# Order of GpSimd's masks and bias splits in attention, and of the shared expert's products in the last expert stage

## The diff under test

In `attend`, `beside` is called before the mask of batch 2 and on, with `b - 2` in place of `b - 3`, and the addition for the second half of the rotated keys stands before the mask of batch 2. In `sparse_stage`, for the gated layer alone: the first shared down product stands after `shared_up(5)` in place of `shared_up(7)`, and VectorE's `begin(0)` after `gate(5)`; TensorE waits for both additions to X once, before the first `turn`, in place of before each of the first two expert down products; it also waits for 12 of the 16 scatters, and runs four products into `Y[1]` that nothing reads.

```diff
             def mask_keys(b):
+                if beside is not None and b >= 2:
+                    beside(pool, b - 2)
                 if b >= 2:
                     pool.wait_ge(m.scored, U0 + (b - 1) * NG)
...
             mask_keys(1)
             if turned:
                 inputs.add(pool, 0, 1)
-            mask_keys(2)
-            if turned:
                 inputs.add(pool, 1, 1)
-            for b in range(3, B):
-                if beside is not None:
-                    beside(pool, b - 3)
+            for b in range(2, B):
                 mask_keys(b)
...
                 if j >= 2:
                     pe.wait_ge(y_weighed.sem, y_weighed.at(j - 1))
-                elif gated:
-                    pe.wait_ge(begun.sem, begun.at(j + 1))
...
             if gated:
-                for u in range(UPS, 2 * FC):
+                for u in range(UPS, 6):
                     shared_up(u)
-                for half in range(2):
-                    shared_to_down(half)
+                shared_to_down(0)
+                for u in range(6, 2 * FC):
+                    shared_up(u)
+                shared_to_down(1)
+                pe.wait_ge(begun.sem, begun.at(2))
             else:
...
                 pe.wait_ge(begun.sem, begun.at(2))
-                pe.wait_ge(scattered.sem, scattered.at(16 * 12))
-            for i in range(0 if gated else 14):
+
+            pe.wait_ge(scattered.sem, scattered.at(16 * 12))
+            for i in range(4 if gated else 14):
                 nc.tensor.matmul(Y[1][:], m.identb[:], m.q_mask[:, 0:4 * S], start=True, stop=True)
             turn(0)
...
             if gated:
                 for u in range(2 * FC):
                     gate(u, shared_hid[u // FC][:, u % FC, :])
-                for half in range(2):
-                    begin(half, shared_down)
+                    if u == 5:
+                        begin(0, shared_down)
+                begin(1, shared_down)
```

## The computation

```python
x = x + _L0_xattn_ref(_layernorm(x), ctx_1024, mask, mask, W_q, W_kv, W_c)   # rotary, 16 heads of 8
...
def _L3_ffn_ref(x, ...):                      # 7 routed experts, top 2, DFF = 512
    out = _swiglu(flat, shared_gate, shared_up, shared_down)
    probs = softmax(flat @ router_w.T)
    top_vals, top_idx = top_k(probs, 2)       # top_vals normalised to sum 1
    for e in range(7):
        routed = routed + combine[:, e:e + 1] * _swiglu(flat, routed_gate[e], routed_up[e], routed_down[e])
    return (out + routed).reshape(orig_shape)
```

## Baseline

| quantity | value |
|---|---|
| median of 3 runs | 1315.62 us |
| profiled execution | 1314.59 us, span 1312.8 us |
| mean granted TensorE clock | 0.903 |
| TensorE matmul busy | 1040.6 us (79%) |
| VectorE busy | 844.3 us (64%) |
| ScalarE busy | 529.3 us (40%) |
| GpSimd busy | 569.0 us (43%) |
| GpSimd masks `KH_a<-KT_a` (L630) | 24 of 1060 ns mean |

### Profiler output for the unedited kernel

The page is one execution under the profiler, slowest core; times in us unless marked ns, Lnnn a source line. Parts: engine busy times, 40 slices in busy tenths (PEclk is TensorE's granted clock), DMA queues, the critical chain, the costliest instruction groups (busy, mean ns, idle before and its releaser), DMA issues. The chain is left out here.

```text
span 1312.8 us, 30114 instructions
## 1 busy us (share of the span) xinstructions
PE 1040.6 (79%) x12237; PEld 728.4 (55%) x12247; DVE 844.3 (64%) x1502; ACT 529.3 (40%) x1330; POOL 569.0 (43%) x384
## 2 busy tenths in 40 slices
PE   6638888888889999995475996897496989856895
PEld 2226676666674555553373565555394545523795
DVE  6459999999887764667133775587123868745243
ACT  2534444444434641651041561275062757412121
POOL 3389999999956332101463300211443111002332
PEclk9858999999899999998597996999598989978898
DMA  2188989899872000000761000000681000002792
GB/s 112 38 221 213 232 226 231 233 231 231 210 270 98 2 1 1 1 2 1 192 194 55 0 2 1 1 2 1 208 270 51 1 1 1 1 1 75 253 309 88
DMA packets 74377, 139.78 MB, mean 106 GB/s; under 512 B 8144, under 2 KB 28384, under 8 KB 73888
## 3 DMA queue, kind: packets, MB, share of 16 engines
q1 hardware_dynamic: 70272, 129.67, 34.8%
q0 software_dynamic: 3968, 8.18, 1.7%
HBM read 128.06 MB, written 14.82 MB: 109 GB/s over the span
## 5 line engine op out<-in xcount | busy, mean ns | idle before, releaser
L826 ACT ACTIVATE shifted_a<-scores,nmax_a 128x128 f32<-128x128 f32 x768 | 208.7, 389 | 80.7 <-DVE nmax_a L772 78.8
L1380 ACT ACTIVATE decay<-decay 128x1016 f32<-128x1016 f32 x128 | 123.9, 1002 | 151.3 <-PE decay L1266 151.2
L772 DVE TENSOR_REDUCE nmax_a<-scores 128x4 f32<-128x512 f32 x192 | 123.6, 686 | 74.8 <-PE scores L669 73.1
L362 POOL TENSOR_TENSOR rstd<-ve,neghalf 128x4 f32<-128x4 f32 x30 | 31.5, 1050 | 277.5 <-DVE ve L348 277.5
L1266 PE MATMUL decay<-delta,A_pairs 32*128 32x127 f32 x2048 | 83.8, 303 | 75.8 <-DVE small_pack L1424 35.1
L778 DVE COPY PTs_a<-PT 128x512 f32<-128x512 f32 x192 | 123.2, 682 | 2.7 <-PE PT L679 2.5
L1266 PEld LDWEIGHTS decay<-delta,A_pairs 32*128 32x128 f32 x2048 | 70.5, 203 | 96.0 <-DVE small_pack L1424 41.0
L1678 POOL DMA_INDIRECT results<-xs_s x76 | 72.9, 959 | 115.8 <-DVE xs_s L1848 109.0
L679 PE MATMUL PT<-mamba_pack,shifted_a 128*128 128x128 f32 x768 | 107.1, 281 | 4.9 <-DVE PTs_a L778 3.1
L679 PEld LDWEIGHTS PT<-mamba_pack,shifted_a 128*128 128x128 f32 x768 | 83.0, 142 | 33.1 <-issue 19.8
L1238 POOL TENSOR_TENSOR pos_bias<-pos_bias,B 128x1024 f32<-128x1024 f32 x36 | 84.8, 2379 | 0.0
(11 more groups left out here) (450 smaller groups left out, 2261.6 us busy)
## 6 DMA issues: line engine op xcount, KB each, us to landing
pos_bias<-du_rows SPq DMA_DIRECT2D x72, 256.0 KB, 5.1
small_pack<-L3f_w SPq DMA_DIRECT2D x15, 768.0 KB
XN<-du_rows SPq DMA_DIRECT2D x38, 256.0 KB, 4.8
XNT<-du_rows SPq DMA_DIRECT2D x38, 256.0 KB, 4.9
O<-du_rows SPq DMA_DIRECT2D x36, 256.0 KB, 4.8
masked_cos<-du_rows SPq DMA_DIRECT2D x36, 256.0 KB, 5.2
masked_sin<-du_rows SPq DMA_DIRECT2D x36, 256.0 KB, 5.0
small_pack<-L2f_w SPq DMA_DIRECT2D x15, 514.0 KB
```

Source lines behind the costliest of these rows:

```text
L772: nc.vector.tensor_reduce(nmax[:, u % 4, :], scores[u % 4], AX.X, ALU.min).then_inc(m.maxed, 1)
L826: t = nc.scalar.activation(shifted[u % 4][:, j, :], scores[u % 4][:, j, :], ACT.Exp, scale=-1.0, bias=nmax[:, u % 4, j:j + 1])
L1380: nc.scalar.activation(x, x, ACT.Exp).then_inc(decayed, 1)
```

## On the chip

Change in run time: +0.74%.

The changed kernel takes 1323.59 us, the median of 20 runs (1316.69 to 1338.94), against 1315.71 us for the kernel before (20 runs): a ratio of 1.0074, 95% interval 1.0051 to 1.0095, or about 9.7 us more (6.7 to 12.5). Ratios leave out executions more than 1.5% above the fastest of the same kernel, so they need not be the quotient of the medians. The profiled execution has a span of 1323.7 us where it was 1312.8 us.

What follows compares the result with a forecast made beforehand. It took an in-order, nearly full TensorE to be held directly by late masks in the first cross attention. 1315.6 + 2.6 (attention) + 0.3 (last expert stage) = 1318.5 us, range 1312.5 to 1322.5.

Steps and rivals of the forecast that it cites:

- late masks in the first cross attention: First cross attention: batch 2's mask comes 2.55 us late and batch 4's 2.64 us late, overlapping, for +2.6 us.
- +0.3 us for the last expert stage: Last expert stage: the net of 2.3 us of new costs and a gain bounded to some 2 us.
- costs of 2.3 us: Last expert stage: about 1.4 us waiting for gates plus about 0.9 us of warming products are new.
- a gain of 2 us: Last expert stage: longer products in between may cover some TensorE starvation, with the gain bounded to some 2 us.
- the lateness of batch 4: First cross attention: batch 4's mask, ready at 434.21 and wanted at about 431.57, is 2.64 us late, overlapping batch 2's delay.
- The second rotated attention: The other rotated attention: its second key half is already added before it needs the mask, so the cost is 0.
- the unlikely case: Attention: an idle TensorE falls to half clock and costs 3 us more, 1321.5 us; slower overall was given 0.35.
- the last down product's wait for its gates: Last expert stage: with the first shared down product moved ahead, the last waits about 1.4 us for the up products' gate.
- the warming products before the first turn: Last expert stage: four warming products now stand before the first turn and cost about 0.9 us.
- the wait for the addition to X: Last expert stage, before the first turn: 0.7 us, not new because it already stood before the copy behind it.
- TensorE's starvation: Second down product of the last expert stage: TensorE was starved and finished slowly, 28 matmuls in 6.74 us, up to 1235.37.
- The limit set on the gain: Last expert stage: sorted rows are asked for only when the scatter is done, bounding the gain to some 2 us.

## Looking back

### Why the prediction was wrong

The prediction gave 1318.5 us, 1312.5 to 1322.5, by +2.6 us for late masks in the first cross attention and +0.3 us for the last expert stage. Measured: 1323.59 us against 1315.71 us (ratio 1.0074, 1.0051 to 1.0095, or 9.7 us more). The main cause is the attention: with its part of the change alone the kernel took 1.0082 and, run again, 1.0063 of the time before (8 to 11 us). The last stage's part alone took 1.0028 (3.7 us). Two steps failed: the attention was priced at its wait alone, with nothing in the sum for the clock, and the last stage at costs of 2.3 us with a gain of 2 us against them.

**The late mask: right, and nearly right in size.** It was read that the mask of batch 2 would fall behind a 4.53 us bias subtraction on GpSimd and come 2.55 us after TensorE wants it, and that the lateness of batch 4 would not add to this. Three traces with the new order show TensorE waiting 2.00, 2.52 and 2.09 us at exactly that score, and for no other mask. With only the rotation's addition moved ahead of the mask, and the splits left in place, the wait was gone and the time 1.0013 (0.9983 to 1.0042). The second rotated attention, priced at nothing, took 40.0 to 40.1 us from first to last mask in every trace, with either order of the additions.

**The clock: named as the unlikely case, and left out of the sum.** The prediction had a half-clock stretch, brought by the idle wait, as "3 us more" beside the sum. From the first mask to the end of the following feed-forward, an execution with the old masks took 111.2 to 111.4 us in five traces and 108.0 us in one, which was the trace that the prediction rested on; three traces with the new order took 117.0 to 117.1 us, and one with the wait filled by useless products 115.6 us. The feed-forward alone tells what the clock costs there: 41.2 us at a granted clock of 1.00, 44.6 us at 0.92, with nothing in it changed. In the old order such a loss came once in these two stages, in the attention or behind it or half in each; in the new order it came in both. So the attention part costs 5.7 us by these traces (117.0 less 111.3): about 2.4 us of waiting and 3.3 us of clock. Its runs measured 8 to 11 us, with intervals down to 3.7 us; the traces do not locate the difference. From the norm ahead of this attention to the norm of the last expert stage four traces with the new order took 804.2 to 807.9 us, 806.4 on average, and six with the old one 797.9 to 806.2 us, 801.3 on average: 5.2 us apart.

Why the clock falls twice is open, and the mechanism that the prediction named is not shown. The fall ahead of the late mask is not the change's doing: in the changed kernel it begins at 409.9 us, 12 us before TensorE waits for the mask, just after TensorE waited 0.51 and 0.38 us for ScalarE, and it came at the same rows in a kernel whose attention was untouched (there at 410.7 us); the traces that keep the full clock have the same two waits. That it came in three traces of the new order is therefore chance as far as can be told. What goes with the new order is the fall in the feed-forward behind it: 44.6 us in all four such traces, where the old order, after the same fall in the attention, kept 41.2 us (two traces). Whether the later arrival brings it, or chance, no run here separates. With nine products run in place of most of the idle wait, a half clock came at 422 us all the same (1.0042, 1.0017 to 1.0068, which overlaps the 1.0063 without them). The Trainium skill's page "TensorE: Matmul & The Clock Gate", section "What's actually happening", says that the throttled state is the default and activity lifts it, and that the number of slow matmuls is "run-variable" for the same kernel. The trace agrees with the second: the same, unchanged attention took 42.2 us in three executions, 43.8 us in one and 45.4 us in one.

**The last stage: costs too small, and no gain against them.** The prediction charged 1.4 us for the last down product's wait for its gates and 0.9 us for the warming products before the first turn, took the wait for the addition to X as nothing new, and set some 2 us against these 2.3 us because longer products in between would cover TensorE's starvation. The order alone costs 1.7 us (from VectorE's last instruction for the slots to the first expert product 32.9 us in place of 31.2 us; 2.4 us against the 30.6 us average of five executions with the old stage, and 2.4 us by its own runs, 1.0018). What stands before the turn costs 1.7 us more (34.6 us with both): the wait for the addition is 1.01 us and not nothing. The gain of 2 us did not come. So the step was worth 3.4 to 4.1 us in place of 0.3.

The order's cost lies near the 1.4 us charged, but by luck. The wait for the gates is 1.41 us where signals are on time (with the scatter held back); in the changed kernel it is 8.44 us.

What was read as starvation of TensorE in the second down product was two things. From 1223.1 to 1228.6 us it had 1.28 us of work; the 28 matmuls in 6.74 us behind that ran without a gap, at a granted clock of 0.52, and were slow by the clock. What held the changed kernel's stage up was a third thing: in the later half of GpSimd's 16 scatters TensorE's completion signals come late. ScalarE still gets one on time 9.5 us into the scatter (1223.59 us), but the changed kernel's first down product ends by its record at 1227.12 us, and VectorE gets its signal at 1236.95 us. The scatter does it, not the weight loads: with the loads taken out of the stretch (54 GB/s left) ScalarE still waited 11.46 us, and with the scatter held back under loads of about 400 GB/s VectorE went on 0.05 us after the product. In the old order the two last units' signals left ahead of the worst of it (the last silu at 1221.61 us), and the late signal behind them served an addition that nobody waited for. The new order puts the down product ahead of these two units; their signals came 0.06 us apart behind the down product's, and then silu, gate and the whole second down product followed. None of its 32 matmuls began earlier than 25.9 us after the slots, and the first 16 ran again at a clock of 0.50, where the kernel before had 28 left at 23.0 us. So TensorE's idle time was not covered but grew.

The limit set on the gain was well read: in the kernel before the sorted rows, asked for at 1230.23 us, had landed 2.9 us later, about 2 us before the first turn (1235.20 us). In the changed kernel they had landed at 1240.5 us, and the first turn came at 1246.26 us.

**The sum.** 5.7 us in the attention and behind it and 3.4 us in the last stage (34.6 less 31.2) make 9.1 us, inside the measured 6.7 to 12.5 us. The two parts' own runs add up to more, 12 to 14.5 us, so the 8 to 11 us of the attention part may be high; the runs do not settle it.

### What to carry to other kernels

On an engine that serves a full, in-order TensorE, work with a deadline goes ahead of work without one: one 4.53 us filler placed ahead of a 1.04 us mask made TensorE wait 2.0 to 2.5 us. Before believing a sum of durations from one execution, ask whether its stretches at full clock are the rule; here the traced one was 3.3 us better than five others in the two stages concerned. A row that takes twice as long as its like, without gaps, is slow by its clock and not starved: read the granted clock of its window first. And before moving a producer ahead, look at whether its signal is already late in the trace: a wait that ends by "remote" long after the product's record is a warning that whatever is put behind that product will be late too.

### What the runs showed of the hardware that was not expected

TensorE's records and its semaphore updates part in the later half of GpSimd's scatter by indirect DMA: by up to 9.8 us (record ended 1227.12, update 1236.95), with three updates, of products whose records lie 3.4 us apart, arriving within 0.12 us. They came when the scatter's last packets were through (73 of them from 1235 to 1237 us, none from 1237 on); the last scatter's own record had ended at 1234.13. The Trainium skill's page "Perfetto Trace Analysis", section "DMA Instruction — SWDGE (GPSIMD)", says that the profiler's end for such a DMA is the end of descriptor generation and not of the transfer; the trace agrees that packets still move after the record's end. What holds the updates back is not shown, nor whether the products themselves finished late or only their signals.

The granted clock of one and the same stage differs between executions by enough to hide a change: 41.2, 42.9 or 44.6 us for the feed-forward of layer 0. It can fall to half in a stretch where TensorE had just waited no more than 0.51 and 0.38 us, and with the same two waits it can stay at 1.00.
